# A recurrent mixing layer on 8 cores: the layout of the copied value rows, the pairing of the mixes, and a new order of all steps

**Trace summary.** One profiled execution on the slowest core, in us unless ns is written; L12 is line 12 of the kernel. 1 busy time (PEld: TensorE's weight loads), 2 busy tenths in 40 slices (PEclk: granted clock), 3 DMA queues, 4 the chain that ended last, 5 costly groups with the idle time before them and its releaser, 6 DMA issues. The chain is left out here.

```text
span 256.8 us, 3215 instructions; the slowest of 8 cores (249.1 to 256.8 us)
## 1 busy us (share of the span) xinstructions
PE 208.1 (81%) x1080; PEld 133.3 (52%) x1080; DVE 175.0 (68%) x297; ACT 67.7 (26%) x171; POOL 158.4 (62%) x157
## 2 busy tenths in 40 slices
PE   6858999818939989929879859775869959999995
PEld 2435777505627666626536435344544525745944
DVE  3714246498899999398996699793999920249204
ACT  2213123330301322112323103352132316144230
POOL 2306365537779999877987469985889877021000
PEclk9795799986967999788997979999597999999999
DMA  6996015555551598554495522578554010000002
GB/s 158 291 335 230 0 36 125 126 133 128 130 163 52 128 168 228 131 163 147 109 163 158 173 109 66 130 154 142 158 132 101 4 41 0 3 0 33 11 0 82
DMA packets 9185, 29.78 MB, mean 116 GB/s; under 512 B 1136, under 2 KB 2800, under 8 KB 8144
## 3 DMA queue, kind: packets, MB, share of 16 engines
q1 hardware_dynamic: 8304, 25.01, 38.6%
q10 hardware_dynamic: 864, 4.56, 5.5%
HBM read 10.69 MB, written 1.05 MB: 46 GB/s over the span
## 5 line engine op out<-in xcount | busy, mean ns | idle before, releaser
L1026 POOL TENSOR_TENSOR state<-state,pr 128x1024 f32<-128x1024 f32 x32 | 71.8, 2244 | 2.6
L849 DVE TENSOR_TENSOR state<-state,ps_k 128x1024 f32<-128x1024 f32 x32 | 38.6, 1211 | 19.4 <-DMA state<-v_first 13.7
L862 DVE TENSOR_TENSOR_SCAN state<-ps_k,carried,state 128x256 f32<-128x256 f32 x64 | 42.6, 730 | 0.2
L862 DVE TENSOR_TENSOR_SCAN state<-ps_k,c_later,state 128x256 f32<-128x256 f32 x64 | 42.4, 729 | 0.1
L511 PE MATMUL ps_y<-state,c_later 128*32 128x256 f32 x256 | 20.7, 408 | 8.9 <-POOL state L1026 8.6
L1031 POOL TENSOR_TENSOR head_rs<-head_var,minus_half 128x16 f32<-128x16 f32 x8 | 23.3, 2913 | 1.8 <-ACT head_var L709 1.8
L400 PE MATMUL ps_a<-mixed_r,W_Wr 128*128 128x256 f32 x64 | 20.2, 475 | 0.0
L463 PE MATMUL ps_d<-t_all,c_lora 32*128 32x256 f32 x64 | 16.8, 444 | 4.2 <-DVE mixed_v L830 4.0
L400 PE MATMUL ps_a<-mixed_g,W_Wg 128*128 128x256 f32 x64 | 19.4, 458 | 0.0
L400 PE MATMUL ps_a<-mixed_v,W_Wv 128*128 128x256 f32 x64 | 18.3, 446 | 0.0
L400 PEld LDWEIGHTS ps_a<-mixed_r,W_Wr 128*128 128x128 f32 x64 | 14.9, 241 | 5.4 <-issue 2.7
(11 more groups left out here) (102 smaller groups left out, 312.8 us busy)
## 6 DMA issues: line engine op xcount, KB each, us to landing
state<-v_first SPq DMA_DIRECT2D x16, 512.0 KB
state<-xxx SPq DMA_DIRECT2D x16, 512.0 KB
W_Wv<-in_Wv ACTq DMA_DIRECT2D x1, 1024.0 KB, 10.9
W_Wk<-in_Wk ACTq DMA_DIRECT2D x1, 1024.0 KB, 10.0
W_Wr<-in_Wr ACTq DMA_DIRECT2D x1, 1024.0 KB, 13.4
W_Wg<-in_Wg ACTq DMA_DIRECT2D x1, 1024.0 KB, 15.2
W_Wo<-in_Wo SPq DMA_DIRECT2D x1, 1024.0 KB, 14.3
W_fWr<-in_fWr SPq DMA_DIRECT2D x1, 1024.0 KB, 16.0
```

What stands on the lines that cost most here:

```text
L849: nc.vector.tensor_tensor(four, four, ps_k[par][:, 0:N].unsqueeze(1).to_broadcast([P, Q, N]), ALU.mult)\
L862: nc.vector.tensor_tensor_scan(column, ps_k[par][:, N:2 * N], column, (s0, carried)[b][:, g, i, q:q + 1], ALU.mult, ALU.add)\
L1026: nc.gpsimd.tensor_tensor(before, before, pr[:, s % 2, :].unsqueeze(1).to_broadcast([P, Q, N]), ALU.mult).then_inc(rs_set, 1)
```

**Timings so far.**

| what | before |
|---|---|
| median of three runs | 264.13 us |
| the profiled execution's own time | 258.56 us |
| its span on the slowest core (core 2) | 256.8 us |
| spans of the 8 cores | 249.1 to 256.8 us |
| PE busy | 208.1 us (81%) |
| DVE busy | 175.0 us (68%) |
| POOL busy | 158.4 us (62%) |
| ACT busy | 67.7 us (26%) |

**Reference program.**

```python
xa = _ln(x, ln1_w, ln1_b)
sx = concat([state[:, 1][:, None], xa[:, :-1]]) - xa          # the row before, less this row
t = tanh((xa + sx * maa_x) @ maa_w1).reshape(B, L, 5, 32)
mw, mk, mv, mr, mg = einsum('blfd,fdc->blfc', t, maa_w2)      # five low-rank products, 32 deep
xw, xk, xv, xr, xg = (xa + sx * (maa_j + m_j) for each kind j)
w = exp(-exp(time_decay + tanh(xw @ decay_w1) @ decay_w2))
r, k, v = xr @ Wr.T, xk @ Wk.T, xv @ Wv.T;  g = silu(xg @ Wg.T)
def step(s, (k_l, v_l, w_l, r_l)):                            # s: 16 x 16 per head
    a = k_l[..., :, None] * v_l[..., None, :]
    out = einsum('bhs,bhst->bht', r_l, faaaa * a + s)
    return a + w_l[..., None] * s, out
y = groupnorm_per_head(outs) * gn_w + gn_b
x = x + y * g @ Wo.T
xc = _ln(x, ln2_w, ln2_b);  sxc = row before - xc
rr = sigmoid((xc + sxc * fmaa_r) @ fWr.T)
kk = square(relu((xc + sxc * fmaa_k) @ fWk.T))
out = x + rr * (kk @ fWv.T)
```

**Patch.** Four things change together.

1. Value channels are numbered anew, so that a slot is copied from 16 partitions, each to 8, in place of 8 partitions, each to 16. ScalarE now writes each projected value tile twice (to both halves of the partitions), in four activations of 64 x 256 in place of one of 128 x 256, and the tile that holds them is twice as large. `rows` makes 8 transfers of 16 rows per group in place of 4 of 32. The weights' columns and the small constant matrices are permuted on the host to match.
2. The low-rank mixes of kinds w and v, and of k and r, are issued as pairs: the matmuls of two kinds alternate, each on its own 32 rows of TensorE and into its own PSUM bank. Before, each kind was a step of its own.
3. `spread` on ScalarE is two activations of 128 x 128 with a semaphore step each, in place of one of 128 x 256.
4. The whole list of steps is ordered anew, with six `warm` steps (1 to 4 matmuls whose result isn't read). Among the moves: `key` 1 now stands before the last slots, and it stood after them; the four `project v` of the first half follow one another, with no other PE work between them but `mix kr`.

```diff
+COPIES = 4
 def schedule():
-        ("low_rank", 0), ("norm", 1, 2), ("stats", 1, 2), ("mix", 0, "v", 0), ("mix", 0, "v", 1), ("mix", 0, "r", 0),
-        ("turn", 1, 2), ("mix", 0, "k", 0), ("mix", 0, "w", 0), ("project", 0, 0, "v"), ("project", 0, 1, "v"),
-        ("mix", 0, "w", 1), ("fetch", 0, 1, 0), ("mix", 0, "g", 0), ("stats", 1, 3), ("fetch", 0, 1, 1),
-        ("project", 0, 2, "v"), ("rows", 0), ("project", 0, 3, "v"), ("mix", 0, "k", 1), ("decay", 0),
...
+        ("shift", 1, 1), ("low_rank", 0), ("mix", 0, "wv", 0), ("mix", 0, "wv", 1), ("stats", 1, 2),
+        ("mix", 0, "kr", 0), ("project", 0, 0, "v"), ("project", 0, 1, "v"), ("stats", 1, 3), ("mix", 0, "kr", 1),
+        ("project", 0, 2, "v"), ("project", 0, 3, "v"), ("norm", 1, 2), ("decay", 0), ("mix", 0, "g", 0),
+        ("rows", 0, 0), ("mix", 0, "g", 1), ("project", 0, 0, "w"), ("fade", 0, 0), ("read", 0, 0, 0),
...
-        ("centre", 7), ("blend", "fmaa_k", 1), ("project", 1, 3, "g"), ("variance", 7), ("fetch", 1, 3, 1),
-        ("blend", "fmaa_r", 1), ("out", 2, (0, 1, 2)), ("out", 3, (0, 1, 2)), ("spread", 7), ("gated", 7), ("key", 1),
...
+        ("read", 1, 3, 0), ("read", 1, 3, 1), ("project", 1, 3, "g"), ("slot", 1, 3, 2), ("reduce", 6, 1), ("key", 1),
+        ("load", 3), ("warm", 2), ("sum_y", 6), ("reduce", 6, 2), ("reduce", 6, 3), ("centre", 6), ("read", 1, 3, 2),
...
-        xxx = sb("xxx", [P, G, N])
+        v_late = sb("v_late", [P, 2, Q, N])
+        xxx = v_late[:, 0, :, :]
...
-        v_all = [sb("v_first", [P, Q, N]), xxx]
+        v_all = [sb("v_first", [P, 2, Q, N]), v_late]
...
             def fetch(b, g, i):
-                    sp.wait_ge(v_set, G * (b + 1))
+                    sp.wait_ge(v_set, COPIES * G * (b + 1))
...
-                runs = v_all[b][32 * i + g:32 * i + 32:G, :, :].rearrange("p q t -> p (q t)")
-                repeated = runs.unsqueeze(1).to_broadcast([HG, HEAD, Q * N])
+                runs = v_all[b][G * (i % 2) + g::HG, i // 2, :, :].rearrange("p q t -> p (q t)")
+                repeated = runs.unsqueeze(1).to_broadcast([HEAD, HG, Q * N])
                 sp.dma_start(state[:, n % BUFS, 1:1 + Q * N], repeated).then_inc(v_in[n % BUFS], 16)
-            def rows(s):
+            def rows(s, h):
...
                 for q in range(Q):
-                    sp.dma_start(v_rows[32 * q:32 * q + 32, s % 2, :], v_all[b][g::G, q, :]).then_inc(v_rows_in[s % 2], 16)
+                    sp.dma_start(v_rows[32 * q + HEAD * h:32 * q + HEAD * h + HEAD, s % 2, :],
+                                 v_all[b][64 * h + g:64 * h + 64:G, h, q, :]).then_inc(v_rows_in[s % 2], 16)
...
             def spread(s):                                    # TensorE
-                pe.wait_ge(rep_set, s + 1)
                 for t in range(TILES):
+                    pe.wait_ge(rep_set, TILES * s + t + 1)
                     last = nc.tensor.transpose(ps_f[:, P * t:P * t + P], fin_s[:, P * t:P * t + P], ident)
...
                 if kind == "v":                               # ScalarE, project
-                    nc.scalar.activation(v_all[b][:, g, :], src, ACT.Copy).then_inc(v_set, 1)
+                    for half in range(2):
+                        for into in range(2):
+                            nc.scalar.activation(v_all[b][64 * into:64 * into + 64, half, g, :], src[64 * half:64 * half + 64, :],
+                                                 ACT.Copy).then_inc(v_set, 1)
...
             def spread(s):                                    # ScalarE
-                nc.scalar.activation(fin_s[:, :].rearrange("p (t j h) -> p t j h", t=TILES, j=HEAD),
-                                     head_rs[:, :, :].unsqueeze(2).to_broadcast([P, TILES, HEAD, HG]), ACT.Copy)\
-                    .then_inc(rep_set, 1)
+                for t in range(TILES):
+                    nc.scalar.activation(fin_s[:, P * t:P * t + P].rearrange("p (a h e) -> p a h e", a=HG, h=HG),
+                                         head_rs[:, t, :].unsqueeze(1).unsqueeze(3).to_broadcast([P, HG, HG, 2]), ACT.Copy)\
+                        .then_inc(rep_set, 1)
...
-    jh = np.arange(C).reshape(G, HG, HEAD).transpose(0, 2, 1).reshape(C)
-    by_j = np.arange(C).reshape(G, HG, Q, SLOTS).transpose(2, 3, 1, 0).reshape(C)
+    jh = np.arange(C).reshape(G, HG, Q, 2, 2).transpose(0, 2, 3, 1, 4).reshape(C)
+    by_j = np.arange(C).reshape(G, HG, Q, 2, 2).transpose(2, 3, 1, 4, 0).reshape(C)
+    by_k = np.arange(C).reshape(G, HG, 2, HEAD // 2).transpose(0, 2, 1, 3).reshape(C)
```

More of the change, by code:

```diff
@@ L127, in schedule @@
-        ("blend", "fmaa_r", 1), ("out", 2, (0, 1, 2)), ("out", 3, (0, 1, 2)), ("spread", 7), ("gated", 7), ("key", 1),
-        ("out", 2, (3,)), ("stats", 2, 2), ("out", 3, (3,)), ("stats", 2, 3), ("norm", 2, 2), ("rows", 6),
-        ("shift", 2, 2), ("fetch", 1, 3, 2), ("norm", 2, 3), ("receptance", 1), ("turn", 2, 2),
-        ("blend", "fmaa_r", 2), ("blend", "fmaa_k", 2), ("value", 1), ("turn", 2, 3), ("fetch", 1, 3, 3),
-        ("receptance", 2), ("key", 2), ("key", 3), ("shift", 2, 3), ("blend", "fmaa_r", 3), ("receptance", 3),
@@ L132, in schedule @@
-        ("blend", "fmaa_k", 3), ("value", 2), ("rows", 7), ("value", 3),
+        ("stats", 1, 0), ("warm", 2), ("fetch", 0, 0, 0), ("fetch", 0, 0, 1), ("stats", 1, 1), ("fetch", 0, 0, 2),
+        ("fetch", 0, 0, 3), ("norm", 1, 0), ("norm", 1, 1), ("turn", 1, 0), ("turn", 1, 1), ("shift", 1, 0),
+        ("shift", 1, 1), ("low_rank", 0), ("mix", 0, "wv", 0), ("mix", 0, "wv", 1), ("stats", 1, 2),
+        ("mix", 0, "kr", 0), ("project", 0, 0, "v"), ("project", 0, 1, "v"), ("stats", 1, 3), ("mix", 0, "kr", 1),
@@ new lines, in schedule @@
+        ("project", 0, 2, "v"), ("project", 0, 3, "v"), ("norm", 1, 2), ("decay", 0), ("mix", 0, "g", 0),
+        ("rows", 0, 0), ("mix", 0, "g", 1), ("project", 0, 0, "w"), ("fade", 0, 0), ("read", 0, 0, 0),
+        ("project", 0, 0, "k"), ("project", 0, 0, "r"), ("shift", 1, 2), ("rows", 0, 1), ("kv", 0, 0, 0),
+        ("kv", 0, 0, 1), ("read", 0, 0, 1), ("slot", 0, 0, 0), ("slot", 0, 0, 1), ("turn", 1, 2), ("diagonal", 0),
+        ("project", 0, 1, "w"), ("fetch", 0, 1, 0), ("kv", 0, 0, 2), ("slot", 0, 0, 2), ("kv", 0, 0, 3),
@@ new lines, in schedule @@
+        ("project", 0, 0, "g"), ("slot", 0, 0, 3), ("norm", 1, 3), ("kv", 0, 1, 0), ("shift", 1, 3), ("rows", 1, 0),
+        ("head_sums", 0), ("slot", 0, 1, 0), ("turn", 1, 3), ("kv", 0, 1, 1), ("fade", 0, 1), ("sum_y", 0),
+        ("project", 0, 1, "k"), ("rows", 1, 1), ("read", 0, 0, 2), ("project", 0, 1, "r"), ("reduce", 0, 0),
+        ("slot", 0, 1, 1), ("fetch", 0, 1, 1), ("project", 0, 2, "w"), ("reduce", 0, 1), ("fetch", 0, 1, 2),
+        ("kv", 0, 1, 2), ("kv", 0, 1, 3), ("reduce", 0, 2), ("shift_scaled", 1), ("read", 0, 0, 3),
@@ new lines, in schedule @@
+        ("project", 0, 2, "r"), ("slot", 0, 1, 2), ("slot", 0, 1, 3), ("reduce", 0, 3), ("project", 0, 3, "w"),
+        ("centre", 0), ("kv", 0, 2, 0), ("low_rank", 1), ("fade", 0, 2), ("project", 0, 2, "k"), ("read", 0, 1, 0),
+        ("kv", 0, 2, 1), ("read", 0, 1, 1), ("slot", 0, 2, 0), ("variance", 0), ("spread", 0), ("reduce", 1, 0),
+        ("read", 0, 1, 2), ("reduce", 1, 1), ("reduce", 1, 2), ("diagonal", 1), ("read", 0, 1, 3), ("read", 0, 2, 0),
+        ("fetch", 0, 1, 3), ("reduce", 1, 3), ("gated", 0), ("slot", 0, 2, 1), ("kv", 0, 2, 2), ("head_sums", 1),
@@ new lines, in schedule @@
+        ("read", 0, 2, 1), ("mix", 1, "wv", 0), ("fade", 0, 3), ("project", 0, 3, "k"), ("slot", 0, 2, 2),
+        ("fetch", 0, 2, 0), ("sum_y", 1), ("project", 0, 3, "r"), ("read", 0, 2, 2), ("fetch", 0, 2, 1),
+        ("fetch", 0, 2, 2), ("mix", 1, "wv", 1), ("project", 0, 1, "g"), ("load", 0), ("kv", 0, 2, 3),
+        ("fetch", 0, 2, 3), ("centre", 1), ("variance", 1), ("fetch", 0, 3, 0), ("read", 0, 2, 3), ("slot", 0, 2, 3),
+        ("mix", 1, "kr", 0), ("fetch", 0, 3, 1), ("read", 0, 3, 0), ("decay", 1), ("reduce", 2, 0), ("diagonal", 2),
@@ new lines, in schedule @@
+        ("kv", 0, 3, 0), ("project", 0, 2, "g"), ("reduce", 2, 1), ("kv", 0, 3, 1), ("spread", 1),
+        ("project", 1, 0, "v"), ("read", 0, 3, 1), ("reduce", 2, 2), ("gated", 1), ("project", 1, 1, "v"),
+        ("project", 1, 2, "v"), ("project", 1, 3, "v"), ("slot", 0, 3, 0), ("kv", 0, 3, 2), ("rows", 2, 0),
+        ("slot", 0, 3, 1), ("mix", 1, "kr", 1), ("project", 1, 0, "w"), ("slot", 0, 3, 2), ("kv", 0, 3, 3),
+        ("head_sums", 2), ("sum_y", 2), ("read", 0, 3, 2), ("project", 0, 3, "g"), ("rows", 2, 1), ("slot", 0, 3, 3),
@@ new lines, in schedule @@
+        ("fetch", 0, 3, 2), ("kv", 1, 0, 0), ("reduce", 2, 3), ("diagonal", 3), ("project", 1, 0, "k"), ("centre", 2),
+        ("fade", 1, 0), ("warm", 1), ("project", 1, 1, "w"), ("fetch", 0, 3, 3), ("reduce", 3, 0), ("variance", 2),
+        ("project", 1, 0, "r"), ("read", 0, 3, 3), ("rows", 3, 0), ("reduce", 3, 1), ("read", 1, 0, 0),
```

(60 more changed lines are left out.)

4 lines of the change are left out of this document (1 added, 3 removed).

**Predicted.** The prediction took VectorE, interrupted by slot copies, to bound the slots, and TensorE the end. Waits won (12 us), a key step (3.6 us) and small terms made about 16 us: 264.1 - 16 = 248 us, range 237 to 260 us.

**Effect.** Faster: a run takes 7.5% less time than it did.

The change took the kernel from a median of 263.24 us to 246.45 us over four runs each; the ratio is 0.925 with a 95% interval of 0.902 to 0.948. The profiled execution took 243.11 us, with a span of 241.3 us on its slowest core (core 5) and 237.0 to 241.3 us over the eight cores, where the kernel before had 258.56, 256.8 and 249.1 to 256.8.

The account below looks back on a forecast made before the run.

Parts of the forecast that it names:

- eight source partitions keep half of the engines at work: Slot copies from 42 to 208 us: inferred from slots 4.7 us apart and a DMA share near five tenths.
- sixteen halve a copy: Slot copies: sixteen source partitions bring a copy from 4.7 to some 2.4 us, so VectorE sets the pace.
- 12 of the 19.4 us of waits as won: VectorE's waits for slots: 12 us won, the rest becoming waits for k, decay, GpSimd's read and TensorE.
- 3.6 us off the end: End of the kernel, limited by TensorE: one key step moved ahead of the last slots takes 3.6 us off.
- the paired mixes to save 1 to 2 us before the first copy: TensorE before the first fetch: pairing the mixes saves 1 to 2 us.
- the added value activations to give back 1 us: Three further value activations of 0.3 us each lose about 1 us of the gain.
- the doubled `rows` transfers to be hidden: SyncE: the doubled rows transfers cost issue time, but that time is hidden.
- Its sum, 16 us off: Whole kernel: all terms together save about 16 us, from 264.1 to 248 us.
- The way in which it could have gone wrong: Slot copies gain nothing, limited by SBUF or queue: 264 us, or 270 if TensorE stalls; within 2% 0.11, slower 0.06.

**Why the prediction came out.**

The main cause of the gain is that the copies of the slots went from half of the DMA engines to all of them. While slots were copied the DMA share stood at 0.54 and 125 GB/s before and at 1.0 and 260 GB/s after, and VectorE's waits for copies fell from 19.4 to 2.9 us. With the new copies alone, in the old order of steps, the kernel took 251.99 us against 265.09 us on the same chip; with the new order alone it took 263.98 us. And with the new kernel's copies cut in two by rows, so that each source again had an outermost size of 8, the share fell to one half and the time rose to 276.19 us, where the same cut by columns, with 16 outermost, gave 243.56 us. The completion events in the traces fit it: eight per transfer as the data lands before and in the cut by rows, sixteen after and in the cut by columns.

The Trainium skill's page "DMA: Bandwidth & Descriptors", in the section "Why a DMA increments its semaphore by 16 and not by 1", says that the number of engines is the largest up to 16 that divides the slowest dimension of both access patterns. By that rule the old copy (8 source rows, 128 destination rows) gets 8 and the new one 16, and the split by rows 8 again; all three agree with the measured shares of 0.54, 1.0 and 0.5.

Step by step:

- The prediction read from slots 4.7 us apart and a DMA share near one half that eight source partitions keep half of the engines at work, and that sixteen halve a copy. The step holds: copies landed some 4.4 us apart before and 2.1 us apart after, where 2.4 were forecast. Its wording, the number of source partitions, holds for each single transfer only: with a slot's copy cut by rows, two transfers together read 16 partitions and the share was still one half. Whether it is the partitions of a transfer or the outermost size of its source, no run tells apart.
- It counted 12 of the 19.4 us of waits as won. The time from the first multiplication by k to the last scan fell by 13.5 us on the slowest core (161.9 to 148.4) and by 12.0 us in the median of cores at full clock (159.6 to 147.6). The size was right. It is a net figure: the copies alone give 15.2 us, and the new order, which has TensorE do more before the last scan, takes some 3 us back.
- It took 3.6 us off the end because one key step moves ahead of the last slots. The step came true in kind and was too large: the tail fell by 2.7 us on the slowest core (52.5 to 49.8) and by 2.9 us with the new order alone. Before, three key steps stood on the chain after the last scan, one of 3.57 us and two of 7.14 us together; after, the two. A projection of 1.73 us left that chain as well, and in exchange it now runs through GpSimd's statistics of the last group (2.92 us). The forecast left out what the same work costs where it went. With the old copies the new order shortened the tail by 2.9 us and lengthened the slots by 4.3 us, and the span was what it was. How much of this is the key step's wasn't measured. In the run that moved it alone it went only as far as the sums of the last group, behind the last scan, and there it made the tail 3.8 us longer (52.5 to 56.3), since TensorE first waited for its input and those sums then stood behind it.
- It expected the paired mixes to save 1 to 2 us before the first copy, and the added value activations to give back 1 us. The saving failed: the first copy was issued 1.3 us later on the slowest core (35.74 to 37.03 us). With the new order alone the first issue came at 32.3 to 35.4 us over the cores, before at 32.3 to 37.3, and after at 33.1 to 37.0; from the first matmul of the mixes to that issue it took 18.7 us there and 17.7 us before (medians of the cores), so no saving shows. What can be read off is the activations' price: from the last value matmul's end to the issue of the copy it took 0.44 us before and 1.65 us after, 1.2 us more, since each activation of 64 rows takes 0.38 us, as long as one of 128 rows. The 1 us counted for them was right.
- It held the doubled `rows` transfers to be hidden. On the whole they are: SyncE spent 7.09 us on the first eight of them, which put the fifth slot copy at 49.67 us, and yet VectorE waited 2.9 us in all for copies on the slowest core.
- Its sum, 16 us off, met 15.5 us in the slowest cores' spans and 16.8 us in the medians. That it came so close is in part luck, as three misses nearly cancelled: on the slowest core the slots gave 1.5 us more than counted, the end 0.9 us less, and the start cost 0.7 us where some 0.5 us were counted as won.
- The way in which it could have gone wrong, that the copies gain nothing because SBUF or the queue limits them, didn't come about: the rate per busy engine stayed (231 and 255 GB/s per unit of share).

What stays open is the order's part in the measured medians. On cores at full clock the order brings nothing (239.2 us with the copies alone, 240.2 us with both). Still, on one chip the copies alone took 249.01 to 254.34 us and the new order with fast copies (cut by columns) 242.69 to 245.81 us. So of the 21.5 us between the medians of before and that kernel, the copies alone gave 13.1, and 8.4 came only with the new order. In the profiled execution of the copies alone, four of the eight cores were granted 0.80 to 0.81 over the last 35 us and more; in that of the copies cut by columns none was. All four executions of the copies alone had a core of 247 us or more. Of the twelve executions with the new order and fast copies (eight of the whole change in two separate measurements, four cut by columns) four had one. This points to a new order that makes the low clock rarer, but so few executions, measured apart, don't show it, and no run of the new order without its `warm` steps was made.
